# Values scaled on ScalarE, one eviction for the first join, and Mamba input products on GpSimd

## The edit

Beta is turned into a column per token and chunk (b_cols) by small transposes, and ScalarE applies it as a scale when it copies the transposed values, eight copies of one chunk each, into one of two buffers; GpSimd's product goes, and the transposes of the values stand earlier in the step of TensorE. The products of the first join all go to PSUM bank 0, and one VectorE instruction on 128 partitions evicts them where four took 32 partitions each. In the Mamba loop ScalarE writes the decays to the PSUM banks that the layer's sums don't use, and GpSimd makes the input products.

```diff
 # ScalarE, Mamba decays
-                        act.activation(mb_da[:, e, :].rearrange("p (b t) -> p b t", b=B)[:, :, 1:],
+                        act.activation(pb(4 * l + 2 * e, 2).rearrange("p (b t) -> p b t", b=B)[:, :, 1:],
...
 # VectorE, Mamba units
-            def drive(unit):
...
-                wait(dve, "scan_done", unit - EH + 1)
-                chain(dve.tensor_tensor(mb_dbu[:, e, :], mb_du[:, l, e, :], mb_B[:, n % 2, :], ALU.mult))
...
                 dve.wait_ge(s["da_done"], unit + 1)
-                dve.tensor_tensor_scan(mb_st[:, e, :], mb_da[:, e, :], mb_dbu[:, e, :], 0.0, ALU.mult, ALU.add
+                dve.wait_ge(s["driven"], unit + 1)
+                dve.tensor_tensor_scan(mb_st[:, e, :], pb(4 * l + 2 * e, 2), mb_dbu[:, e, :], 0.0, ALU.mult, ALU.add
                                        ).then_inc(s["scan_done"], 1)
-                if unit + 1 < 2 * DS * EH:
-                    drive(unit + 1)
...
 # GpSimd, Mamba units
+            for unit in range(2 * DS * EH):
+                l, n, e = unit // (DS * EH), unit // EH % DS, unit % EH
+                if e == 0:
+                    pool.wait_ge(s[f"bc_in{n % 2}"], 32 * (l * DS // 2 + n // 2 + 1))
+                wait(pool, "scan_done", unit - EH + 1)
+                pool.tensor_tensor(mb_dbu[:, e, :], mb_du[:, l, e, :], mb_B[:, n % 2, :], ALU.mult
+                                   ).then_inc(s["driven"], 1)
...
 # VectorE, first join
-                for r in range(NR):
-                    b = slice(r * BLK, (r + 1) * BLK)
-                    i = dve.tensor_scalar(k_y[b, :, 0:BASE], pb(r)[b, 0:P].rearrange("p (c i) -> p c i", i=BASE),
-                                          small[b, BLK:BLK + 1], None, ALU.mult)
-                i.then_inc(s["y_ev"], 1)
+                dve.tensor_scalar(k_y[:, :, 0:BASE], pb(0)[:, 0:P].rearrange("p (c i) -> p c i", i=BASE),
+                                  small[:, BLK:BLK + 1], None, ALU.mult).then_inc(s["y_ev"], 1)
...
 # GpSimd, attention
-            def scaled_values(h):
...
-                pool.tensor_tensor(k_vb, k_qkv[:, 2, :], k_beta, ALU.mult).then_inc(s["vb_done"], 1)
...
 # TensorE, attention: the call moves from behind the last pair products to behind post_norm
             def values_across(h):
-                pe.wait_ge(s["vb_done"], h + 1)
+                pe.wait_ge(s["hsilu"], h * 3 + 3)
                 if h + 1 < H:
-                    pe.wait_ge(s["hlog"], (h + 1) * 2 + 2)
-                else:
-                    pe.wait_ge(s["o_log"], h - 1)
+                    pe.wait_ge(s["hp_sb"], (h + 1) * 3 + 2)
+                wait(pe, "o_log", h - 1)
                 for c in range(NCH):
                     mm = pe.transpose(ps[:, 6 + c // 4, (c % 4) * C:(c % 4 + 1) * C],
-                                      k_vb[:, c * C:(c + 1) * C], ident[:])
+                                      k_qkv[:, 2, c * C:(c + 1) * C], ident[:])
...
 # ScalarE, attention: called between post_ln and post_exp; values_copied was called near the end of the step
-            def values_copied(h):
+            def values_scaled(h, slot):
+
                 act.wait_ge(s["vt_mm"], h + 1)
-                wait(act, "d1_mm", h)
-                act.activation(k_vt.rearrange("p c v -> p (c v)"), pb(6, 2), ACT.Copy).then_inc(s["vt_sb"], 1)
+                act.wait_ge(s["brow_sb"], 2)
+                wait(act, "d1_mm", h - 1)
+                for c in range(NCH):
+                    i = act.activation(k_vt2[slot][:, c, :], pb(6, 2)[:, c * DK:(c + 1) * DK], ACT.Copy,
+                                       scale=b_cols[:, c, h:h + 1])
+                i.then_inc(s["vt_sb"], 1)
```

More of the change, by code:

```diff
@@ L186, in build @@
         k_beta, k_gate, k_rn, k_d, k_ab = m(N), m(N), m(2, N), m(N), m(N)
-        k_khat, k_vb, k_tot = m(N), m(N), m(N)
+        k_khat, k_tot, b_cols = m(N), m(N), m(NCH, H)
         k_qhat = k_qkv[:, 0, :]
@@ L192, in build @@
         k_ntc = [m(NCH, 2, BLK), m(NCH, 2, BLK)]
-        k_vt, k_s, k_rh, k_dl = m(NCH, DK), m(B, DK), m(B, DK), m(NCH, DK)
+        k_vt2, k_s, k_rh, k_dl = [m(NCH, DK), m(NCH, DK)], m(B, DK), m(B, DK), m(NCH, DK)
         k_o, k_on = m(N), m(N)
@@ L207, in build @@
             pads_set aneg_set in_mm in_sb conv_done u_done xp_mm xp_sb bc_out dt_mm dt_abs dt_r dt_ln dt_done
-            bc_in0 bc_in1 scan_done da_done yc_done ya_mm yacc_done da_zero
+            bc_in0 bc_in1 scan_done da_done yc_done ya_mm yacc_done driven
             silu_done gate_done
@@ L215, in build @@
             fa_mm fa_sb brow_sb brow_out kpad_set head_in tail_in beta_in hp_mm hp_sb hconv hsilu hsq hss hlog hrn
-            hd_max hd_ln hd_sp hd_done hg_mm hg_done b_khat b_kb b_kq vb_done nt_zero nd_ev nb_out nb_in bl_done xb_out xu_in
+            hd_max hd_ln hd_sp hd_done hg_mm hg_done b_khat b_kb b_kq nt_zero nd_ev nb_out nb_in bl_done xb_out xu_in
             p0_mm p0_ev p_mm p_ev fq_ev fk_ev y_mm y_ev z_mm z_ev vt_mm vt_sb kt_mm kt_sb d0_mm d0_sb s_mm s_sb
@@ L362, in beta @@
                 wait(sp, "b_kb", h)
-                wait(sp, "vb_done", h)
                 sp.dma_start(k_beta, beta_dram[h:h + 1, :].partition_broadcast(P)).then_inc(s["beta_in"], 16)
@@ L620, in front_project @@
                     pe.wait_ge(s["head_in"], h * 16 + 16)
-                    wait(pe, "vt_sb", h - 1)
-                    if h == 1:
-                        pe.wait_ge(s["hlog"], 2)
+                    wait(pe, "hlog", h * 2)
                 elif n == 0:
@@ L634, in front_decay @@
                 pe.wait_ge(s["hp_sb"], h * 3 + 2)
-                wait(pe, "o_log", h - 2)
+                wait(pe, "vt_sb", h)
                 halves(6, "hp_mm", [(w_head[:, HFB:HFB + P], f_T)])
@@ L672, in post_norm @@
                 else:
+                    pe.wait_ge(s["hlog"], min(h + 3, H) * 2)
                     pe.wait_ge(s["vt_sb"], min(h + 2, H))
@@ L691, in self_products @@
                 if h == 0:
-                    pe.wait_ge(s["brow_sb"], 1)
+                    pe.wait_ge(s["brow_sb"], 2)
                 pe.wait_ge(s["b_khat"], h + 1)
@@ L745, in join16_y @@
                         b = slice(r * BLK, (r + 1) * BLK)
-                        mm = pe.matmul(ps[b, r, c * BASE:(c + 1) * BASE], k_ntc[slot][b, c, 0, :],
+                        mm = pe.matmul(ps[b, 0, c * BASE:(c + 1) * BASE], k_ntc[slot][b, c, 0, :],
                                        k_x[b, c, r * BLK:r * BLK + BASE], start=True, stop=True)
@@ L799, in join64_z, with first_values @@
                 mm.then_inc(s["z_mm"], 1)
-            def first_values(h):
+            def first_values(h, slot):
                 pe.wait_ge(s["z_ev"], h * 3 + 3)
@@ L805, in first_values @@
                 for b in range(B):
-                    mm = pe.matmul(ps[:, 0, b * C:(b + 1) * C], k_up[:, 2 * b, :], k_vt[:, 2 * b, :],
+                    mm = pe.matmul(ps[:, 0, b * C:(b + 1) * C], k_up[:, 2 * b, :], k_vt2[slot][:, 2 * b, :],
                                    start=True, stop=True)
@@ L854, in step @@
                     post_norm(h - 1)
+                if 0 <= h + 1 < H:
+                    values_across(h + 1)
                 if 0 <= h < H:
@@ L883, in step @@
                 if 0 <= h < H:
-                    first_values(h)
+                    first_values(h, slot)
                 if 0 <= h + 1 < H:
@@ L894, in step @@
                     pair_products(h + 1, 1 - slot, 6)
-                    values_across(h + 1)
                 if 0 <= h < H:
@@ L915, in _ @@
                                    start=(k == 0), stop=(k == KD - 1))
+            mm.then_inc(s["fa_mm"], 1)
+            pe.wait_ge(s["brow_sb"], 1)
+            for c in range(NCH):
+                mm = pe.transpose(ps[:, 4, c * H:(c + 1) * H], b_rows[0:H, c * C:(c + 1) * C], ident[0:H, 0:H])
             mm.then_inc(s["fa_mm"], 1)
@@ L1015, in _ @@
             act.wait_ge(s["dt_done"], 2)
-            act.wait_ge(s["da_zero"], 1)
             for l in range(2):
+                act.wait_ge(s["dt_done"], 3 + l)
                 for n in range(DS):
@@ L1107, in _ @@
                            ).then_inc(s["brow_sb"], 1)
+            act.wait_ge(s["fa_mm"], 4)
+            act.activation(b_cols.rearrange("p c h -> p (c h)"), ps[:, 4, 0:NCH * H], ACT.Copy
+                           ).then_inc(s["brow_sb"], 1)
             dl = k_dl.rearrange("p (b two) v -> p b two v", two=2)
@@ L1117, in front_copy @@
                 else:
-                    wait(act, "vb_done", h)
+                    wait(act, "vt_mm", h)
                 pos = (2, 1, 3)[n]
@@ L1248, in step @@
                     post_ln(h - 1)
+                if 0 <= h + 1 < H:
+                    values_scaled(h + 1, 1 - slot)
+                if 0 <= h - 1 < H:
                     post_exp(h - 1)
@@ L1284, in step @@
                 if 0 <= h + 1 < H:
-                    values_copied(h + 1)
                     scores_placed(h + 1, 1 - slot)
@@ L1408, in _ @@
```

(30 more changed lines are left out.)

## The computation

```python
# Mamba, both layers: 256 channels, 16 states, 1024 time steps in 4 sequences
def step(state, inp):
    d, b, c, u = inp
    dA = jnp.exp(d[..., None] * A)
    state = state * dA + (d * u)[..., None] * b[:, None, :]
    y = jnp.einsum('bdn,bn->bd', state, c)
    return (state, y)
...
# delta-rule attention of the second layer: 16 heads of 128
beta = jax.nn.sigmoid((hidden_states @ Wb).astype(jnp.float32))
...
def step(S, inp):
    qt, kt, vt, gt, bt = inp
    S = S * gt[..., None]
    pred = jnp.einsum('bhk,bhkv->bhv', kt, S)
    delta = (vt - pred) * bt[..., None]
    S = S + kt[..., None] * delta[:, :, None, :]
    o = jnp.einsum('bhk,bhkv->bhv', qt, S)
    return (S, o)
```

## Where the time went without the edit

| what | value |
|---|---|
| time, median of three (lowest, highest) | 2250.37 us (2244.51, 2252.14) |
| the profiled execution's own time | 2247.13 us |
| its span | 2245.3 us |
| busy over the span: VectorE, TensorE, ScalarE, GpSimd | 66%, 68%, 45%, 16% |
| Mamba stretch, 160 to 480 us: VectorE, ScalarE, GpSimd busy | 305.74, 74.49, 0.11 us |
| attention stretch, 1080 to 2030 us: VectorE, TensorE, ScalarE, GpSimd busy | 843.11, 757.02, 686.30, 252.82 us |
| B and C rows of a state, 512 KB each: issue to landing | 4.5 us, median of 64 |

### Its profile

The page is one execution under the profiler, slowest core; times in us unless marked ns, Lnnn a source line. Parts: engine busy times, 40 slices in busy tenths (PEclk is TensorE's granted clock), DMA queues, the critical chain, the costliest instruction groups (busy, mean ns, idle before and its releaser), DMA issues.

```text
span 2245.3 us, 37188 instructions
## 1 busy us (share of the span) xinstructions
PE 1529.4 (68%) x15840; PEld 899.4 (40%) x15840; DVE 1486.7 (66%) x2122; ACT 1000.1 (45%) x1162; POOL 358.1 (16%) x254
## 2 busy tenths in 40 slices
PE   3425555660445999961658888888888788876497
PEld 0101111120323555521235555555555555554257
DVE  6669999949541111123388999999999999973411
ACT  3232222211201333310656777777777777744320
POOL 0000000000062000054022222222222222230000
PEclk9957868785677999985988999999999999988697
DMA  6312333310123555522011122111111221111000
GB/s 225 136 40 94 112 104 120 113 38 0 48 80 125 166 173 171 165 90 67 19 43 44 48 48 48 34 44 45 48 48 44 48 48 46 31 40 30 0 0 19
DMA packets 168085, 159.33 MB, mean 71 GB/s; under 512 B 74968, under 2 KB 139928, under 8 KB 166384
## 3 DMA queue, kind: packets, MB, share of 16 engines
q1 hardware_dynamic: 163312, 144.36, 21.4%
q0 software_dynamic: 4608, 12.59, 1.8%
HBM read 118.84 MB, written 38.08 MB: 70 GB/s over the span
## 4 chain that ended last, share of the span: by engine, by line
PE 31%; DVE 25%; issue 8%; ACT 8%; POOL 4%; DMA 2%; SPq 0%; POOLq 0%; DVEq 0%; ACTq 0%
PE ps L523 6%; PE ps L610 6%; DVE arena L1661 5%; DVE arena L1591 4%; PE ps L573 3%; PE ps L935 3%; PE ps L572 2%; DVE y_acc L1726 2%; DVE y_acc L1724 2%; POOL arena L1838 2%; POOL xe_scratch L1831 2%; PE ps L717 1%; ACT arena L1125 1%; PE ps L948 1%; PE ps L942 1%
## 5 line engine op out<-in xcount | busy, mean ns | idle before, releaser
L470 PE MATMUL ps<-arena,ident 128*128 128x512 f32 x256 | 173.8, 816 | 172.4 <-DVE arena L1428 172.4
L1865 POOL TENSOR_TENSOR arena<-arena 128x512 f32<-128x512 f32 x112 | 163.9, 1464 | 620.2 <-PE ps L717 555.8
L610 PE MATMUL ps<-x_T,arena 128*128 128x512 f32 x384 | 181.3, 616 | 31.4 <-ACT arena L1125 15.9
L1553 DVE TENSOR_TENSOR arena<-arena,ps 48x384 f32<-48x384 f32 x32 | 17.8, 556 | 265.1 <-PE ps L523 265.1
L1661 DVE TENSOR_TENSOR arena<-arena 128x1024 f32<-128x1024 f32 x112 | 181.4, 1619 | 5.8 <-PE ps L722 4.9
L1591 DVE SCALAR_TENSOR_TENSOR arena<-arena,par 128x1024 f32<-128x1024 f32 x96 | 135.2, 1409 | 64.7 <-ACT arena L1125 63.0
L470 PEld LDWEIGHTS ps<-arena,ident 128*128 128x128 f32 x256 | 54.0, 233 | 292.3 <-DVE arena L1428 189.0
L1021 ACT ACTIVATE arena<-arena,a_neg 128x1020 f32<-128x1020 f32 x64 | 73.2, 1145 | 215.9 <-DVE arena L1422 215.8
L1422 DVE TENSOR_TENSOR_SCAN arena<-arena 128x1024 f32<-128x1024 f32 x64 | 146.1, 2283 | 1.5 <-ACT arena L1021 1.5
L523 PE MATMUL ps<-arena 128*128 128x384 f32 (+1 forms) x384 | 135.0, 502 | 2.0 <-ACT arena L1074 1.0
L1831 POOL DMA_INDIRECT xe_scratch<-x_tok,arena x48 | 48.4, 1008 | 472.0 <-DVE arena L1527 457.6
(11 more groups left out here) (287 smaller groups left out, 3484.8 us busy)
## 6 DMA issues: line engine op xcount, KB each, us to landing
arena<-bc_scratch SPq DMA_DIRECT2D x64, 512.0 KB, 4.5
arena<-diag_scratch SPq DMA_DIRECT2D x32, 512.0 KB, 5.4
arena<-in_w_gu SPq DMA_DIRECT2D x34, 368.0 KB, 3.1
xe_scratch<-arena SPq DMA_DIRECT2D x12, 1024.0 KB, 5.2
arena<-xe_scratch SPq DMA_DIRECT2D x32, 384.0 KB, 3.7
ye_scratch<-arena SPq DMA_DIRECT2D x32, 384.0 KB, 2.7
arena<-in_w_d SPq DMA_DIRECT2D x34, 256.0 KB, 3.1
arena<-beta_scratch SPq DMA_DIRECT2D x16, 512.0 KB, 4.0
```

The costliest lines, as they stand in the source:

```text
L470: mm = pe.matmul(ps[:, 4 * (1 - l) + 2 * e + hf, :], ident[:], mb_yc[:, e, hf * HALF:(hf + 1) * HALF], start=(n == 0), stop=(n == DS - 1))
L610: mm = pe.matmul(ps[:, bank + hf, :], w, x[:, hf * HALF:(hf + 1) * HALF], start=(n == 0), stop=(n == len(lhs_rhs) - 1))
L1865: pool.tensor_tensor(v, v, hi, ALU.mult).then_inc(s["fk_ev"], 1)
```

## Forecast, written ahead of the run

The prediction took VectorE to bound both the Mamba loop and the attention loop. From 2250 us it took off 27 us for Mamba and 38 us for attention, giving 2185 us, range 2148 to 2218.

## Timing with the edit

The kernel now needs 1.3% less time.

The changed kernel took 2218.97 us (median of four, 2216.34 to 2223.94) against 2250.08 us before (median of four): a ratio of 0.9868, 95% interval 0.9843 to 0.9893, so 31 us less. That is faster, as forecast, but half of the forecast 65 us and 1 us outside the range. The profiled execution took 2223.94 us, the longest of the four.

The account below looks back on a forecast made before the run.

Parts of the forecast that it names:

- VectorE bounds the attention loop: Attention loop: VectorE, busy 89% of the time, sets the pace, so time taken off it shortens the loop.
- three quarters of 51 us, 38 us: Attention loop: 3.2 us per head is 51 us for 16 heads, of which 38 us was credited.
- the 3 us per head of the forecast: Attention loop: 3.2 us per head from GpSimd's product, VectorE's 2.1 us behind it, and four evictions made one.
- whether the transposes fit into a wait: Attention loop: TensorE's earlier transposes of the values fall in a wait; no time was charged for them.
- The mutual exclusion of GpSimd and VectorE: Both loops: operations wholly in SBUF exclude each other; the scan reading PSUM overlaps GpSimd, the output product does not.
- 8.3 us per state step: Mamba loop: row fetch, GpSimd product and output product set the step; 0.85 us off, times 32, is 27 us.
- The strongest way to the other side: Mamba loop: GpSimd takes the port first after every scan, 5.8 us per unit, about 2290 us; slower had chance 0.06.
- the sum: Whole kernel: 2250 less 27 us for Mamba and 38 us for attention, 2185 us.

## Afterwards

### Why the prediction was right about the way and wrong about the size

**The main cause.** The change freed 41 us of VectorE's time in the attention loop (busy 793 us before, 752 us after), and the loop got only 14 us shorter, because a path through TensorE and ScalarE was almost as long as VectorE's and sets the head once VectorE is relieved. With the attention part alone the kernel took 2240.63 us against 2248.45 us, 8 us less. The path runs over four large matmuls with which TensorE projects a head's decays; ScalarE's work follows them, and VectorE's waits for that. In the changed kernel every one of the twelve steady heads (the third to the fourteenth) ended 42.5 to 43.0 us after these decay matmuls, whenever they ended, and that was 11.1 to 17.4 us into the head. With extra matmuls in TensorE's idle spells, which raised its mean granted clock in the loop from 0.93 to 0.96, the loop took 841.6 instead of 857.9 us and the kernel 2206.11 us: more work on TensorE, less time.

**VectorE bounds the attention loop: barely true before the change, not true after it.** The forecast took 89% busy time for a bound that would stay one, and credited the attention with three quarters of 51 us, 38 us. This is the step that failed; the run with that part alone measured 8 us. The trace before shows how little room there was: four of its twelve steady heads already ended 42.5 us after their decay matmuls, seven 43.0 to 43.4 us after, one 45.5. By these rows, relieving VectorE with TensorE's path as it was could shorten a head by 0.65 us on average, some 10 us for 16 heads (an estimate). The freed time was mis-sized too, 41 and not 51 us: the VectorE product behind GpSimd's took 3.38 instead of 1.21 us in ten of fifteen heads only, 2.17 us in the other five, and after the change it still took 2.17 us in four.

**What TensorE's path consists of.** One steady head of the changed kernel had TensorE at full clock and no stall of its issue; it took 53.87 us, against 57.0 us for the shortest steady head before, so the 3 us per head of the forecast are there where TensorE lets them through. The other eleven took 55.2 to 59.9 us. Their decay matmuls ended later: over the twelve heads at 14.9 us on average, where the fast head had 11.1. Some 1.3 us of the difference are the decay matmuls themselves, 3.3 us on average instead of 1.98, as most of them ran at 1.2 instead of 2.4 GHz (in the head followed, at a mean granted clock of 0.53); 0.9 us is a longer wait at the head's start, mostly behind a projection that took 5.1 to 6.8 instead of 3.7 us; 1.7 us are stalls of TensorE's issue, up to 3.8 us in one head. These parts overlap a little, and no run took the stalls away.

**How the gain turned into waiting.** VectorE's waits in the loop grew from 51 to 79 us; these 28 us are the part of the 41 that did not show. The largest is the convolutions' wait for ScalarE's copies, from 25.5 to 45.9 us. In a head that was followed in both traces the decay matmuls end 15.6 us into the head before and 15.8 us after, so ScalarE's copies come no earlier, and VectorE waits 1.08 us for the second join and 1.05 us for a copy soon after the place where it had lost 2.2 us behind GpSimd's product. At the head's end the transposes, which now stand earlier, no longer fill TensorE's time ahead of the next head's projection: it idles for 1.27 us where it had not, and for 1.30 instead of 0.90 us, and the projection takes 5.17 instead of 3.70 us. In the kernel before, that projection took 3.70 us in all steady heads, and so it did again with the extra matmuls; that the earlier transposes are the reason is read from the traces, as no run put them back alone. The forecast asked only whether the transposes fit into a wait; it did not ask what TensorE's clock does where they were taken away.

**VectorE's time is not free now, either.** With a GpSimd product of three quarters of the size back in its place, VectorE was busy 18.7 us longer in the loop, the loop took 10.8 us and the kernel 9 us more: about half of VectorE's added time counts.

**The mutual exclusion of GpSimd and VectorE: right.** The output product took 3.06 us while GpSimd held a product and 1.23 us otherwise; the scan, which now reads PSUM, kept 2.28 us. The Trainium skill, page "SBUF — State Buffer", section "Who interferes with whom", says that a VectorE instruction with two SBUF inputs contends with a GpSimd instruction that reads SBUF, and that the port pair they share is an exclusive lock. The traces agree with that.

**The Mamba loop: right in kind, mis-sized.** The forecast was 8.3 us per state step, from a row fetch of 4.8 us, a GpSimd product of 2.3 us and an output product of 1.2 us, and a gain of 27 us. The step measured 8.74 us (median), since the fetch took 5.3 us from request to GpSimd's start. The forecast used the median landing of all rows, 4.5 us; in the changed kernel the row B, requested first, landed 3.5 us after its request and the row C, requested 0.36 us later, 4.9 us after its own, and GpSimd waited for both. By the median step only 13 us would have been gained; a few steps that found their rows there took 6.93 us, and the stretch fell by 20 us. The Mamba part alone gave 17 us. With each row requested as soon as its own buffer was used up, and GpSimd waiting for the row B alone, the stretch fell by another 51 us and the kernel took 2168.79 us, so the fetch and the wait for its rows set the step. Which of the two, the earlier request or the wait for one row, gave how much was not tried.

**The strongest way to the other side did not come.** It was that GpSimd comes first after every scan, for 5.8 us per unit. In the changed kernel its product held up only every second output product, to 2.6 to 3.2 us. With the rows there early VectorE came first, by 0.04 to 0.11 us in nearly all units, no output product was held up, and a unit took 3.46 us.

**What the sum left out.** The stretch before the attention loop became some 4 us longer (471.1 to 475.3 us from the clearing of the gather buffer to the first head): the transposes that make beta's columns and a projection of 5.40 instead of 3.70 us take 1.7 us each. The last two steps took 101 to 111 us in all of these kernels, with the lower clock in the longer ones; it was not tried what sets that.

### What to carry to other kernels

Before crediting time taken off the busiest engine, follow one step of the loop on the second busiest one, and measure how long each step lasts from the last point at which that engine can hold it up: where this is the same in step after step, that path already sets them, and the busy share of the other engine does not say so. Moving work away from TensorE, or making it arrive earlier at a wait, went with a lower clock for its next large matmuls here, so their price has to be read at both clocks. Where a buffer is used first by one engine and later by another, free its halves separately, and let each engine wait only for the half that it uses: here that was worth more than the whole change.

### What the runs showed of the hardware

Adding matmuls with unused results to TensorE's idle spells made the changed kernel 13 us faster by the medians (2218.97 to 2206.11 us, all four runs below all four), as the granted clock in the loop rose from 0.93 to 0.96.

TensorE's stalls without a releaser come with fetches of its instructions. The DMA view of the changed kernel, 1451 to 1454 us, around a stall of 1.91 us from 1451.96 to 1453.87 us (packets, MB, share):

```profile
q8 instruction: 1, 0.02, 3.1%
```

The one packet in that stretch is an instruction block. Of the 12 such stalls of over 1 us between 1200 and 1900 us, each began 0.3 to 1.2 us after the start of such a packet, in or right behind a burst of many small matmuls. Most of the 83 such packets in that time passed without one. The Trainium skill, page "Runtime: NRT & Kernel Launch", section "Instruction fetch mechanics", says that instructions come in blocks of 16 KiB and that the cost is mostly hidden. The packet's size agrees, and so do the packets that passed unnoticed; in these twelve places the cost was not hidden, if the fetch is what stalls, with 1.1 to 2.4 us each time. That the fetch causes the stall is read from this coincidence and was not tried by a run of its own.
